# Routed expert slots of 128 rows: two experts in one 256-row tile of a mixture-of-experts layer

**Profile.** One profiled execution on the slowest core, in us unless ns is written; L12 is line 12 of the kernel. 1 busy time (PEld: TensorE's weight loads), 2 busy tenths in 40 slices (PEclk: granted clock), 3 DMA queues, 4 the chain that ended last, 5 costly groups with the idle time before them and its releaser, 6 DMA issues. The chain is left out here.

```text
span 1383.9 us, 32529 instructions
## 1 busy us (share of the span) xinstructions
PE 1137.6 (82%) x9218; PEld 891.3 (64%) x9219; DVE 924.7 (67%) x1983; ACT 742.6 (54%) x2241; POOL 540.3 (39%) x634
## 2 busy tenths in 40 slices
PE   5688885999969999999999998765888788827617
PEld 5456664888958999999999997432555555613203
DVE  4699993877645444444444443965999999846768
ACT  2667664667744443344443341454777777718715
POOL 1577773065550000000000000537888788317771
PEclk9799998999989999999999999887999999968959
DMA  3355543477751111111111112212222212000003
GB/s 138 103 161 167 174 138 135 130 246 252 238 183 40 52 45 45 45 45 53 53 45 45 45 39 88 71 31 73 66 61 61 61 61 61 1 1 0 1 0 122
DMA packets 89242, 116.90 MB, mean 84 GB/s; under 512 B 9040, under 2 KB 77520, under 8 KB 89056
## 3 DMA queue, kind: packets, MB, share of 16 engines
q1 hardware_dynamic: 80560, 91.72, 21.2%
q0 software_dynamic: 7472, 22.20, 4.9%
q10 hardware_dynamic: 1152, 2.26, 0.5%
HBM read 70.53 MB, written 45.61 MB: 84 GB/s over the span
## 5 line engine op out<-in xcount | busy, mean ns | idle before, releaser
L1225 PE MATMUL e_psH<-e_xT,W_all 128*128 128x256 f16 x2640 | 302.8, 275 | 5.3 <-ACT e_h L1274 5.3
L1241 PE MATMUL e_psY<-W_all,e_h 128*128 (+1 forms) x2640 | 297.0, 273 | 0.0
L1225 PEld LDWEIGHTS e_psH<-e_xT,W_all 128*128 (+1 forms) x2640 | 258.5, 99 | 37.5 <-issue 4.0
L1241 PEld LDWEIGHTS e_psY<-W_all,e_h 128*128 128x128 f16 x2640 | 258.3, 98 | 29.9
L750 ACT ACTIVATE a_prob<-a_psS,a_ntop 128x64 f32<-128x64 f32 x768 | 207.6, 342 | 88.8 <-DVE a_ntop L930 88.8
L1274 ACT ACTIVATE e_h<-e_psH,e_b 128x256 f32<-128x256 f32 x440 | 182.4, 470 | 107.3 <-DVE e_h L1375 53.9
L387 POOL TENSOR_TENSOR xall<-xall 128x512 f32<-128x512 f32 x8 | 11.7, 1487 | 463.1 <-DVE xall L397 463.1
L1263 ACT ACTIVATE e_xT<-e_psX 128x1024 f16<-128x1024 f16 x55 | 56.3, 1023 | 205.5 <-PE e_psX L1211 198.5
L1377 DVE TENSOR_TENSOR e_h<-e_h 128x512 f16<-128x512 f32 x220 | 153.0, 695 | 7.6
L1375 DVE CAST e_h<-e_h 128x512 f16<-128x512 f32 x220 | 94.1, 428 | 89.1 <-ACT e_h L1274 83.6
L684 PE MATMUL a_psS<-G,a_xT 128*128 (+1 forms) x576 | 147.5, 394 | 0.0
(11 more groups left out here) (210 smaller groups left out, 1931.6 us busy)
## 6 DMA issues: line engine op xcount, KB each, us to landing
stage<-in_w SPq DMA_DIRECT2D x36, 512.0 KB, 5.2
e_x_in<-xs_dram SPq DMA_DIRECT2D x55, 256.0 KB, 2.7
y_dram<-e_y_out SPq DMA_DIRECT2D x55, 256.0 KB, 2.2
xs_dram<-zero SPq DMA_DIRECT2D x32, 312.0 KB
a_x_in<-in_x SPq DMA_DIRECT2D x32, 128.0 KB, 2.0
a_x_res<-in_x SPq DMA_DIRECT2D x32, 128.0 KB, 2.1
x_dram<-a_x_out SPq DMA_DIRECT2D x32, 128.0 KB, 3.0
xs_dram<-a_xs SPq DMA_DIRECT2D x32, 128.0 KB, 1.7
```

The costliest lines, as they stand in the source:

```text
L1225: last = nc.tensor.matmul(psH[u][:, k * SLOT:(k + 1) * SLOT], flatW[:, bass.ds(e * 4096 + ((m * 2 + wh) * 1024 + f * P), P)], xT[:, par, ( ...
L1241: last = nc.tensor.matmul(psY[par][:, r * D:(r + 1) * D], h16[:, par, hh, f * SLOT + r * P:f * SLOT + (r + 1) * P], flatW[:, bass.ds(e * 4 ...
```

**Timings so far.**

| What | Value |
|---|---|
| Median of three runs | 1387.28 us (1386.39 to 1389.06) |
| Span of the profiled execution | 1383.9 us |
| TensorE busy over the span | 1137.6 us, 82% |
| VectorE / ScalarE / GpSimd busy | 924.7 / 742.6 / 540.3 us |
| 410 to 848 us (routed tiles): TensorE busy | 437.17 of 438.00 us, granted clock 0.99 |
| 410 to 848 us: VectorE / ScalarE busy | 210.58 / 177.58 us |

**Computes.**

```python
    def _L0_ffn_ref(x, Wg, W1, b1, W2, b2, Ws1, bs1, Ws2, bs2):
        ...
        logits = xf @ Wg
        top_vals, top_idx = jax.lax.top_k(logits, TOP_K)
        top_w = jax.nn.softmax(top_vals, axis=-1)
        combine = jnp.zeros((T, N_EXPERTS), x.dtype).at[jnp.arange(T)[:, None], top_idx].add(top_w)
        h = jax.nn.relu(jnp.einsum('td,edf->tef', xf, W1) + b1)
        sparse = jnp.einsum('te,tef,efd->td', combine, h, W2)
        sparse = sparse + combine @ b2
        shared = jax.nn.relu(xf @ Ws1 + bs1) @ Ws2 + bs2
        out = sparse + shared
        return out.reshape(B, S, D)
```

**Modification.** Each expert's rows are padded to multiples of 128 instead of 256. The bound of 128-row slots is 71, so there are 36 routed tiles of two halves, and each half has its own expert. `up` runs each half with its own weights and 128 moving columns; `down` already worked by halves of 128 rows and now takes each half's expert; ScalarE's activation is split by halves, since its bias differs. The shared tiles are as before.

```diff
 SLOT = 256
 SHARED = T // SLOT
-ROUTED = (2 * T + EXPERTS * (SLOT - 1)) // SLOT
+HSLOT = SLOT // 2
+HALVES = (2 * T + EXPERTS * (HSLOT - 1)) // HSLOT
+ROUTED = (HALVES + 1) // 2
...
-        def expert(eng, i):
+        def chosen(eng, i):
             if not routed[0]:
-                return 0
-            return eng.value_load(table[0:1, bass.ds(i, 1)], min_val=0, max_val=EXPERTS)
+                return [(0, slice(0, SLOT))]
+            e = [eng.value_load(table[0:1, bass.ds(i * 2 + r, 1)], min_val=0, max_val=EXPERTS) for r in range(2)]
+            return [(e[r], slice(r * HSLOT, (r + 1) * HSLOT)) for r in range(2)]
...
             def up(i, par):
-                e = expert(pe, i)
+                parts = chosen(pe, i)
                 pe.wait_ge(xT_done, i + 1)
                 for u in range(NU):
                     if past(i, 1):
                         pe.wait_ge(relu_done, (i - 1) * FC + 2 * u + 2)
                     for k in range(2):
                         f = 2 * u + k
-                        for m in range(DC):
-                            for wh, xh in ((0, 0), (0, 1), (1, 0)):
-                                last = nc.tensor.matmul(
-                                    psH[u][:, k * SLOT:(k + 1) * SLOT],
-                                    flatW[:, bass.ds(e * 4096 + ((m * 2 + wh) * 1024 + f * P), P)],
-                                    xT[:, par, (xh * DC + m) * SLOT:(xh * DC + m + 1) * SLOT],
-                                    start=m == 0 and wh == 0 and xh == 0, stop=m == DC - 1 and wh == 1)
+                        for e, rows_of in parts:
+                            lo, hi = rows_of.start, rows_of.stop
+                            for m in range(DC):
+                                for wh, xh in ((0, 0), (0, 1), (1, 0)):
+                                    last = nc.tensor.matmul(
+                                        psH[u][:, k * SLOT + lo:k * SLOT + hi],
+                                        flatW[:, bass.ds(e * 4096 + ((m * 2 + wh) * 1024 + f * P), P)],
+                                        xT[:, par, (xh * DC + m) * SLOT + lo:(xh * DC + m) * SLOT + hi],
+                                        start=m == 0 and wh == 0 and xh == 0, stop=m == DC - 1 and wh == 1)
                     last.then_inc(h_ready, 1)
 
             def down(i, par):
-                e = expert(pe, i)
+                parts = chosen(pe, i)
...
                 for r in range(2):
+                    e = parts[r % len(parts)][0]
                     for f in range(FC):
...
             def relu(i, par):
-                e = expert(act, i)
+                parts = chosen(act, i)
...
                     for k in range(2):
-                        nc.scalar.activation(h32[:, u % 2, k * SLOT:(k + 1) * SLOT], psH[u][:, k * SLOT:(k + 1) * SLOT],
-                                             ACT.Relu, bias=b1[:, bass.ds(e * FC + 2 * u + k, 1)],
-                                             scale=1.0 / XS).then_inc(relu_done, 1)
+                        for e, rows_of in parts:
+                            lo, hi = k * SLOT + rows_of.start, k * SLOT + rows_of.stop
+                            last = nc.scalar.activation(h32[:, u % 2, lo:hi], psH[u][:, lo:hi],
+                                                        ACT.Relu, bias=b1[:, bass.ds(e * FC + 2 * u + k, 1)],
+                                                        scale=1.0 / XS)
+                        last.then_inc(relu_done, 1)
```

More of the change, by code:

```diff
@@ L72 @@
 C_THR = C_RESET + EXPERTS * NT
-C_ONE = C_THR + ROUTED
-C_POW = C_ONE + P
+C_ONE = C_THR + 2 * ROUTED
+C_POW = C_ONE + EXPERTS
 C_END = C_POW + 1
@@ L1043, in experts @@
         y_out = sb("y_out", [P, 2, 2, D])
-        table = sb("table", [1, NTILE], I32)
+        table = sb("table", [1, 2 * NTILE], I32)
         idx = sb("idx", [P, 2, 2 * SG], I32)
@@ L1066, in experts @@
         posf = sb("posf", [P, NT, 2])
-        cmp_ = sb("cmp", [1, ROUTED, EXPERTS])
-        cnt = sb("cnt", [1, ROUTED])
+        cmp_ = sb("cmp", [1, 2 * ROUTED, EXPERTS])
+        cnt = sb("cnt", [1, 2 * ROUTED])
         psX = pb("psX", [P, 8 * P], F16)
@@ L1340, in place @@
                                                   TE["tot"][:, :, :].rearrange("p e t -> p (e t)"), 0.0, ALU.mult, ALU.add))
-                then(nc.vector.tensor_scalar(E8["n"][:, :], TE["inc"][:, :, NT - 1], 1.0 / SLOT, 0.5 - 0.5 / SLOT,
+                then(nc.vector.tensor_scalar(E8["n"][:, :], TE["inc"][:, :, NT - 1], 1.0 / HSLOT, 0.5 - 0.5 / HSLOT,
                                              ALU.mult, ALU.add))
                 then(nc.vector.tensor_scalar(E8["n"][:, :], E8["n"][:, :], MAGIC, None, ALU.add))
-                then(nc.vector.tensor_scalar(E8["pad"][:, :], E8["n"][:, :], MAGIC, float(SLOT), ALU.subtract, ALU.mult))
+                then(nc.vector.tensor_scalar(E8["pad"][:, :], E8["n"][:, :], MAGIC, float(HSLOT), ALU.subtract, ALU.mult))
                 then(nc.vector.tensor_tensor_scan(E8["end"][:, :], consts[:, C_ONE:C_ONE + EXPERTS], E8["pad"][:, :], 0.0,
@@ L1359, in place @@
                 then(nc.vector.tensor_scalar(pos[:, :, :], posf[:, :, :], float(T), None, ALU.add))
-                end = E8["end"][0:1, :].unsqueeze(1).to_broadcast([1, ROUTED, EXPERTS])
-                thr = consts[0:1, C_THR:C_THR + ROUTED].unsqueeze(2).to_broadcast([1, ROUTED, EXPERTS])
+                end = E8["end"][0:1, :].unsqueeze(1).to_broadcast([1, 2 * ROUTED, EXPERTS])
+                thr = consts[0:1, C_THR:C_THR + 2 * ROUTED].unsqueeze(2).to_broadcast([1, 2 * ROUTED, EXPERTS])
                 then(nc.vector.tensor_tensor(cmp_[:, :, :], end, thr, ALU.is_le))
                 then(nc.vector.tensor_reduce(cnt[:, :], cmp_[:, :, :], AX_X, ALU.add))
-                nc.vector.memset(table[:, 0:SHARED], 0)
-                nc.vector.tensor_scalar(table[:, SHARED:NTILE], cnt[:, :], float(EXPERTS - 1), 1.0, ALU.min,
+                nc.vector.memset(table[:, 0:2 * SHARED], 0)
+                nc.vector.tensor_scalar(table[:, 2 * SHARED:2 * NTILE], cnt[:, :], float(EXPERTS - 1), 1.0, ALU.min,
                                         ALU.add).then_inc(table_ready, 1)
@@ L1380, in output @@
             def output(i, par):
-                e = expert(dve, i)
+                parts = chosen(dve, i)
                 dve.wait_ge(y_ready, i + 1)
@@ L1741, in constants @@
     c[:, C_RESET:C_RESET + EXPERTS * NT] = np.tile(np.arange(NT) > 0, EXPERTS)
-    c[:, C_THR:C_THR + ROUTED] = np.arange(ROUTED) * SLOT
-    c[:, C_ONE:C_ONE + P] = 1
+    c[:, C_THR:C_THR + 2 * ROUTED] = np.arange(2 * ROUTED) * HSLOT
+    c[:, C_ONE:C_ONE + EXPERTS] = 1
     c[:, C_POW] = -0.5
```

**Forecast.** TensorE's sequencer was to become the bound: 8.4 us for `up`, 4.1 for `down`, 0.9 between and 0.7 more, some 14.1 a tile; 36 tiles take 508 us against 426, 82 more, so 1470 us, range 1415 to 1505.

**After the run.** Change in run time: +12.5%.

The kernel with slots of 128 rows takes 1561.72 us (median of four runs, 1560.34 to 1562.40) against 1386.84 us before: ratio 1.1252, 95% interval 1.123 to 1.1275. It is 175 us slower, the forecast direction, but well past the forecast range.

What follows compares the result with a forecast made beforehand.

Steps and rivals of the forecast that it cites:

- Three tiles fewer give back 33 us if the tile stays as long: Routed tiles on TensorE: 36 instead of 39 at 10.92 us each would save 33 us, but the tile gets longer.
- The array itself could keep up: TensorE's array in `up`: 96 matmuls of 128 columns at 55 ns each, against 109 ns for 256 columns.
- 131 ns an address calculation is the sequencer's own pace: TensorE's sequencer in `up`: 131 ns per calculation is its own pace, not the array's 164; 64 calculations take 8.4 us.
- About 0.9 us lies between the two, and I add 0.7 for transposes and the second load: Sequencer's tile: 0.9 us between `up` and `down` calculations, where registers are loaded, plus 0.7 for transposes and second load.
- ScalarE and VectorE stay below the sequencer's round: Routed tiles: ScalarE's 16 shorter activations and VectorE stay below the sequencer's some 14.1 us a tile.

**Why the prediction was right in direction and too low.**

The forecast was 1470 us, 82 us more than before; the change took 1561.72 us, another 92.

The main cause of the measured outcome: with two experts in a tile, TensorE's sequencer, not its array, sets the pace. It has to work out twice as many weight addresses and read the expert table twice as often, and that round takes 16.5 us a tile where the array needs 11.0. With constant weight addresses in place of the expert's, so that TensorE's sequencer neither calculates addresses nor reads the table, and everything else of the change kept, the kernel took 1363.22 us, 20 us less than the kernel before beside it (1382.83), where the change took 1561.72.

- **"Three tiles fewer give back 33 us if the tile stays as long": right in kind.** The array's tile grows from 10.92 to 11.03 us with the narrower matmuls (I had 11.1, though my terms, 96 x 0.055, 5.24 and 0.44, add up to 10.96). What is left of the gain is the 20 us that constant addresses showed: 29 us less in the steps of the routed tiles, of which some 6 are lost ahead of them in a wait for the gathered rows (they begin at 417.68 us, against 411.71 before).
- **"The array itself could keep up": right.** With the addresses constant the 96 narrow matmuls run 55.8 ns apart; halving the width alone in the kernel before, with one expert, brought it from 1382.83 to only 1395.74 us. The Trainium skill (TensorE: Matmul & The Clock Gate, Back-to-back issue gap) states some 81 ns for each 128-column matmul in a sustained stream with weight loads, and about 56 ns for isolated ones. The 86 ns of the changed kernel (8.3 us for 96) look like the first figure, but the trace with constant addresses has the second, in a stream of 96 with a weight load each; the two differ, and the measurement decides.
- **131 ns an address calculation is the sequencer's own pace: right.** In the changed kernel 64 addresses took 8.3 us (8.4 forecast) and 32 took 4.0 us (4.1 forecast). Why it is that long was read wrongly: I counted the weight loads and matmuls that follow an address into the 131 ns. When both halves of `up` shared one expert's addresses, 96 matmuls with 32 addresses took 5.6 us, not the 6.9 that this reading gives (46 ns a calculation and 28 ns for each of 192 weight loads and matmuls). Its 32 addresses took 4.3 us (617.8 to 622.1) with twice the weight loads and matmuls behind them, where the kernel before had 4.2; matmuls with a ready address pass the sequencer at next to no cost. The sum was not hurt, since the ratio of matmuls to addresses in `up` stayed the same. The Trainium skill (Advanced Engine Details and Errata, Sequencer Loop) has engine instructions pushed into a queue and control instructions executed in the sequencer's microcode; the trace agrees, for in the changed kernel the reads ahead of `up` start at 647.0, while the eight transposes that stand before them in the program run on the array from 647.97.
- **"About 0.9 us lies between the two, and I add 0.7 for transposes and the second load": the step that failed.** These 1.6 us were all that I gave the sequencer for a tile beside its address calculations: from those of `up` to those of `down`, and on to the next `up`. A read of the table, with the register work around it, holds the sequencer for 0.6 to 0.75 us, and there are four in a tile: two ahead of `down` and two ahead of `up`. I priced two loads a tile, as there were before, and left out the branch at the end of every second step; the transposes, which I did count, hold the sequencer for some 0.3 us at most (from 646.6, the last address of `down`, to 646.9, the work for the next read). In the trace of the change the stretch between the last address of `up` and the first of `down` is 1.6 us (656.9 to 658.5), and the one from `down` to the next `up` 2.0 (646.6 to 648.6) or, with the loop's branch, 2.4 (662.5 to 664.9). That is 3.8 us in place of 1.6, and 36 x 2.2 = 79 us of the 92 that were missing; the addresses took 12.3 us a tile, not 12.5, which takes 7 us off. With the table never read on TensorE, and all 96 address calculations kept, the two stretches were 0.2 us (619.8 to 620.0) and 0.4 us (624.0 to 624.4, without a branch), the idle stretch ahead of `down` was gone, and the kernel took 1436.02 us, some 126 us less than the change.
- **A term I did not have: the clock.** In 8 tiles `down` took 7.0 to 7.1 us in place of 5.4. Granted clock in one of them, in the kernel after (stretch, its length, matmul busy time and count, granted clock, DMA share, GB/s):

```profile
624.00:625.00 1.00, 0.00 (x0) 1.00 0.00 0
625.00:626.00 1.00, 0.89 (x5) 0.54 0.00 0
626.00:627.00 1.00, 1.00 (x6) 0.50 0.00 0
627.00:628.00 1.00, 1.00 (x6) 0.50 0.00 0
628.00:629.00 1.00, 1.00 (x9) 0.76 0.00 0
629.00:630.00 1.00, 1.00 (x11) 1.00 0.00 0
```

The array did nothing from 624 to 625 us, then the clock stood at 0.50, that is 1.2 GHz, to past 628. `down` ran 6 matmuls in a microsecond there, and 11 in the one at 1.00. The sequencer did not make up for it: in another of these tiles the 32 addresses of `down` took 4.9 us (607.5 to 612.4) in place of 4.0. The eight steps with such a `down` took 17.6 us on average, the other 28 took 16.2: 8 x 1.4 = 11 us of the 92. The mean granted clock of the stretch from 600 to 700 us was 0.97, against 1.00 before and 1.00 in each of the four other variants (one expert's addresses for both halves, no table read, constant addresses, and the kernel before with narrow matmuls).
- **A term put at nothing: what lies outside the steps of the routed tiles.** This is the rest, some 10 us. The steps begin 4 us later (415.84 us against 411.71), behind a wait for the gathered rows. In the four other variants they began at 413.48 to 418.71 us, and at 415.04 in the one with the old padding, so that these 4 us are not shown to come from the change. Another 5 us lie behind the steps, where the `up` of the last routed tile and the reads after it take 9.86 us (1009.18 to 1019.04) in place of 5.24.
- **ScalarE and VectorE stay below the sequencer's round: right.** ScalarE is busy for 34 of 100 us between 600 and 700, VectorE for 31.

The reads and the second set of addresses do not add up as prices: taking the second set of `up` away alone brought 151 us (1410.41), taking the reads away alone 126 (1436.02), and taking away both, with all other address calculations, 198 (1363.22). Each of the first two brings the round near the array's 11 us (to 12.3 and 13.2), and past that there is nothing to win. Each also holds the 11 us of the clock, which stood at 1.00 from 500 to 800 us in these kernels.

**What to carry to other kernels.**

An address that hangs on a register has a price on the engine's sequencer, and it is hidden only as long as the matmuls behind it keep the array busy for longer. Count for one round of a loop all that the sequencer itself does (address calculations, table reads, branches), read each price from the sequencer's own rows in the trace, and set the sum against the array's time; a kernel that shows a full array may have little of that slack. Halving a tile doubles this work while the array's work stays, so the padding that it saves has to be worth more than the slack that is used up.

**What the runs showed that I had not expected.**

- An address calculation is recorded with 46 ns, but the next one starts some 125 to 132 ns later on average (64 in 8.3 us, 32 in 4.0 us), in `up` and `down` alike. What fills the gap is not in the profile.
- A read of a table entry in SBUF is recorded with 0.30 us, and holds TensorE's sequencer for 0.6 to 0.75 us with the register work around it. In the kernel before, a read at 614.4 us went by while the array still had matmuls of `up` to do, and the array showed no idle time.
- A compare-and-branch took 208 ns on TensorE's sequencer, where the Trainium skill (Advanced Engine Details and Errata, Control Flow Timing) states about 108.
- In the changed kernel the clock fell to 1.2 GHz in 8 tiles after an idle stretch of 1.4 to 1.5 us, and not in the others with the same stretch. Why those 8 was not tried.
